# A fixed pattern of steps in the first layer, joint pair copies, and normalisation ahead of gathers

**Trace summary.** One profiled execution on the slowest core, in us unless ns is written; L12 is line 12 of the kernel. 1 busy time (PEld: TensorE's weight loads), 2 busy tenths in 40 slices (PEclk: granted clock), 3 DMA queues, 4 the chain that ended last, 5 costly groups with the idle time before them and its releaser, 6 DMA issues. The chain is left out here.

```text
span 603.4 us, 16985 instructions; the slowest of 8 cores (584.1 to 603.4 us)
## 1 busy us (share of the span) xinstructions
PE 504.6 (84%) x6988; PEld 443.1 (73%) x6988; DVE 391.2 (65%) x535; ACT 355.9 (59%) x594; POOL 252.8 (42%) x244
## 2 busy tenths in 40 slices
PE   0489788789769999799999999983859997999996
PEld 0378667568657888587887888873748996799995
DVE  4545766866856878567887878675946868444430
ACT  2344465466655687667878787866534448344443
POOL 5456667555535767546676767670000000000000
PEclk9988999989988999989999999996888999899999
DMA  6464564565553645955454535430399388494000
GB/s 126 82 131 100 117 119 109 115 132 117 113 108 84 104 111 95 229 127 105 104 107 112 116 97 107 104 59 16 96 300 327 72 169 284 120 336 157 0 1 1
DMA packets 89542, 74.08 MB, mean 123 GB/s; under 512 B 62855, under 2 KB 79880, under 8 KB 87224
## 3 DMA queue, kind: packets, MB, share of 16 engines
q1 hardware_dynamic: 79736, 62.79, 43.9%
q10 hardware_dynamic: 7968, 8.39, 4.5%
q0 software_dynamic: 1760, 1.81, 1.9%
HBM read 47.96 MB, written 8.07 MB: 93 GB/s over the span
## 5 line engine op out<-in xcount | busy, mean ns | idle before, releaser
L336 POOL TENSOR_TENSOR m_diag<-m,minus_diag 117x468 fp32r<-117x468 f32 x152 | 163.3, 1084 | 132.4 <-DVE m L649 130.5
L539 PE MATMUL psS<-q_heads,q_bd 128*117 128x156 f32 x1032 | 181.6, 313 | 15.9 <-DMA q_heads<-q_rows 8.0
L539 PEld LDWEIGHTS psS<-q_heads,q_bd 128*117 128x117 f32 x1032 | 159.5, 190 | 27.4 <-ACT e_sb L707 11.5
L649 DVE TENSOR_REDUCE m<-psS 117x12 f32<-117x468 f32 x172 | 106.5, 625 | 74.2 <-PE psS L539 57.5
L970 PE MATMUL ps<-xT,w_part 128*128 128x256 f32 x960 | 127.7, 294 | 20.2 <-DVE w_part L897 17.9
L970 PEld LDWEIGHTS ps<-xT,w_part 128*128 128x128 f32 x960 | 122.3, 199 | 25.7 <-DVE w_part L897 18.7
L707 ACT ACTIVATE e_sb<-psS 117x468 f32<-117x468 f32 x172 | 91.7, 563 | 57.4 <-PE psS L548 36.2
L548 PE MATMUL psS<-m_diag,ones_block 117*117 117x468 f32 x172 | 85.0, 494 | 15.4 <-POOL m_diag L336 14.8
L893 ACT ACTIVATE w_part<-w_ring 128x1280 fp32r<-128x1280 f32 x32 | 40.7, 1272 | 64.3 <-PE ps L970 53.4
L897 DVE TENSOR_TENSOR w_part<-w_ring,w_part 128x1280 fp32r<-128x1280 f32 x32 | 47.7, 1491 | 46.5 <-ACT w_part L893 46.4
L357 ACT ACTIVATE v_sb<-psP,is_sample 117x512 f32<-117x512 f32 x99 | 60.8, 685 | 21.3 <-PE psP L297 20.8
(11 more groups left out here) (63 smaller groups left out, 398.2 us busy)
## 6 DMA issues: line engine op xcount, KB each, us to landing
q_heads<-q_rows SPq DMA_DIRECT2D x132, 78.0 KB
w_ring<-in_dnn_w SPq DMA_DIRECT2D x8, 1280.0 KB, 11.4
w_ring<-in_att_w SPq DMA_DIRECT2D x8, 1280.0 KB, 13.5
q_rows<-qr ACTq DMA_DIRECT2D x66, 117.0 KB
q_bd<-q_rows SPq DMA_DIRECT2D x99, 78.0 KB
o_dense<-o_back SPq DMA_DIRECT2D x186, 39.0 KB
w_ring<-x SPq DMA_DIRECT2D x19, 117.0 KB
wide<-x SPq DMA_DIRECT2D x19, 117.0 KB
```

The source lines that it names most:

```text
L336: engine.tensor_tensor(m_diag[:, b % RING], m[:, b % RING, :].unsqueeze(2).to_broadcast([T, HEADS, F]), minus_diag[0:T, :].unsqueeze(1).to ...
L539: last = nc.tensor.matmul(psS[0:T, b % RING, j * HC:(j + 1) * HC], q_bd[u % Q_RING][:, hf, g].rearrange("p s f -> p (s f)"), q_heads[u % Q ...
L649: nc.vector.tensor_reduce(m[:, b % RING, :], psS[0:T, b % RING, 0:HALF * HC].rearrange("p (h f) -> p h f", h=HEADS), AX_X, ALU.max).then_i ...
```

**Timings so far.**

| | before |
|---|---|
| time, median of 3 runs | 604.98 us (601.52 to 614.27) |
| profiled execution: its time, its span | 605.2 us, 603.4 us (core 5, the slowest; 584.1 to 603.4) |
| busy: TensorE, VectorE, ScalarE, GpSimd | 504.6, 391.2, 355.9, 252.8 us |
| mean of one scores matmul (three per bank), L539 | 313 ns |
| mean of one shift matmul, L548 | 494 ns |
| granted TensorE clock, 50 to 100, 100 to 150, 150 to 200 us | 0.97, 0.97, 0.90 |
| granted TensorE clock, 200 to 250, 250 to 300, 300 to 350 us | 1.00, 0.93, 1.00 |
| TensorE busy in each of these six stretches of 50 us | 42.59, 40.42, 39.44; 47.11, 44.46, 47.21 us |

**Reference program.**

```python
dense_part = dense_input[:, :, None] * dense_embed[None]
sparse_part = sparse_embed[jnp.arange(N_SPARSE)[None, :], sparse_input]
all_input = jnp.concatenate([dense_part, sparse_part], axis=1).reshape(b, -1)
...
for i in range(ATT_LAYERS):
    att = _interact(att, att_wq[i], att_wv[i], att_wr[i])
# in _interact:
q = jnp.einsum('bfe,oe->bfo', x, wq).reshape(b, f, H, d)
v = jnp.einsum('bfe,oe->bfo', x, wv).reshape(b, f, H, d)
scores = jnp.einsum('bihd,bjhd->bhij', q, q) / d ** 0.5
attn = jax.nn.softmax(scores, axis=-1)
out = jnp.einsum('bhij,bjhd->bihd', attn, v).reshape(b, f, e)
return jax.nn.relu(out + jnp.einsum('bfe,oe->bfo', x, wr))
...
return jax.nn.sigmoid(linear_out + dnn_out + att_out).squeeze()
```

**Modification.** In the first layer (`starting` units) the values now always go in the step of the transposes and behind them, the projection always two steps later; the spread of the values on ScalarE moves from one step behind the values to two. In the later layers the high split moves to four steps ahead of the projection and the low split to three. Pair copies take two chunks at once, after every second chunk. On GpSimd, the normalisation is issued ahead of the step's gather.

```diff
@@ -239,10 +239,11 @@
                 out=xt[c % XT_RING][:, n % GATHERS, :], out_offset=None, in_=a["table"],
                 in_offset=bass.IndirectOffsetOnAxis(ap=rows[:, n:n + 1], axis=0)).then_inc(gathered[c % XT_RING], 16)
 
-        def pair_chunk(sp, c):
+        def pair_chunks(sp, c, last):
+            src = x_all[:, c:last + 1].rearrange("p c g s f -> p (c g s f)")
             for half in range(2):
-                copy_pair(sp, x_pair[half], x[c].rearrange("p g s f -> p (g s f)"), half, PACK * filled[c] // 2,
-                          PACK * G4 * c, F, x_paired[c % 2])
+                copy_pair(sp, x_pair[half], src, half, PACK * (G4 * (last - c) + filled[last] // 2),
+                          PACK * G4 * c, F, x_paired[c // 2 % 2])
 
         def write_q(act, u):
             for hf in range(HALVES):
@@ -415,10 +416,12 @@
 
 
         starting = lambda u: u + 2 < CHUNKS
-        values_at = lambda u: (start(u) + 2 if starting(u) else start(u + 1) - 6) // HALF // 2 * 2
-        turn_at = lambda u: (start(u) + 0) // HALF // 2 * 2
-        project_at = lambda u: (start(u) + (10 if starting(u) else 0)) // HALF // 2 * 2
-        split_at = lambda u: turn_at(u) + 1 if starting(u) else project_at(u) - (2 if u + 2 != CHUNKS else 1)
+        turn_at = lambda u: start(u) // HALF // 2 * 2
+        values_at = lambda u: turn_at(u) if starting(u) else (start(u + 1) - 6) // HALF // 2 * 2
+        spread_at = lambda u: values_at(u) + (2 if starting(u) else 1)
+        high_at = lambda u: turn_at(u) + (1 if starting(u) else -4)
+        low_at = lambda u: high_at(u) + 1
+        project_at = lambda u: turn_at(u) + (2 if starting(u) else 0)
         add_at = lambda u: -(-start(u) // HALF) + 1
         mixed_at = lambda u: -(-(start(u + 1) + 2 * HALF) // (2 * HALF)) * 2 + 1
         first_slot = -2
@@ -479,7 +482,7 @@
                 act.wait_ge(res_added, k + 1)
                 if first(k):
 
-                    act.wait_ge(x_paired[k % 2], PAIR * (k // 2 + 1))
+                    act.wait_ge(x_paired[k // 2 % 2], PAIR * (k // 4 + 1))
                 act_relu(act, x[k % X_RING], x_relued)
 
         def await_heads(engine):
@@ -520,10 +523,10 @@
 
                             sp.wait_ge(s_done, -(-start(j - Q_RING + 1) // HALF))
                         read_q(sp, j)
-                    if j < CHUNKS:
+                    if j < CHUNKS and (j % 2 == 1 or j == CHUNKS - 1):
                         sp.wait_ge(x_taken, j + 1)
                         sp.wait_ge(x_dense, j + 1)
-                        pair_chunk(sp, j)
+                        pair_chunks(sp, j - j % 2, j)
                     if u in (15, 16):
                         load_w0(sp, a, w_ring, w0_in, u - 15)
 
@@ -578,11 +581,6 @@
                                 e_sb[:, k // HALF % E_RING, k % HALF * QUADS + q, :], start=True, stop=True)
                     if due:
                         last.then_inc(mix_done, len(due))
-                    u = at(b, values_at)
-                    if u is not None and 0 <= u + 1 < units:
-
-                        pe.wait_ge(qr_copied, 2 * min(u + (2 if starting(u) else 3), units))
-                        pe_values(pe, u + 1, layer(u + 1))
                     u = at(b, project_at)
                     if u is not None and u + 2 < units:
 
@@ -603,6 +601,11 @@
                             pe.wait_ge(qr_copied, 2 * c)
                         pe.wait_ge(gathered[c % XT_RING], GATHER * (c // XT_RING + 1))
                         pe_turn(pe, c)
+                    u = at(b, values_at)
+                    if u is not None and 0 <= u + 1 < units:
+
+                        pe.wait_ge(qr_copied, 2 * min(u + (2 if starting(u) else 3), units))
+                        pe_values(pe, u + 1, layer(u + 1))
 
             @block.vector
             def _(dve):
@@ -660,7 +663,7 @@
                         if u:
                             dve.wait_ge(normed, u)
                         dve_turn_mixed(dve)
-                    u = at(b - 1, split_at)
+                    u = at(b, low_at)
                     if u is not None and u + 2 < units:
                         dve.wait_ge(x_high, u + 3)
                         dve_low(dve, u + 2)
@@ -684,10 +687,10 @@
                         if b >= RING:
                             pool.wait_ge(shifted, b - RING + 1)
                         diagonal(nc.gpsimd, b, diag_pool)
+                    if b < heads_cut:
+                        pool_heads(pool, b)
                     for n in late[b:b + 1]:
                         gather_one(pool, n)
-                    if b < heads_cut:
-                        pool_heads(pool, b)
 
             @block.scalar
             def _(act):
@@ -707,7 +710,7 @@
                         nc.scalar.activation(e_sb[:, k % E_RING].rearrange("p h f -> p (h f)"),
                                              psS[0:T, k % RING, 0:HALF * HC], ACT.Exp, scale=SCALE) \
                           .then_inc(exp_done, 1)
-                    u = at(b - 1, values_at)
+                    u = at(b, spread_at)
                     if u is not None and 0 <= u + 1 < units:
                         act.wait_ge(v_done, 2 * (u + 2))
                         if u + 1 >= V_RING:
@@ -720,7 +723,7 @@
                     if u is not None and u + 2 < CHUNKS:
                         act.wait_ge(x_turned, u + 3)
                         act_take(act, u + 2)
-                    u = at(b, split_at)
+                    u = at(b, high_at)
                     if u is not None and u + 2 < units:
                         if u + 2:
 
@@ -844,7 +847,7 @@
             q = part % Q
             if n == 0 and part == 0:
                 for k in range(2):
-                    act.wait_ge(x_paired[k], PAIR * len(range(k, CHUNKS, 2)))
+                    act.wait_ge(x_paired[k], PAIR * len(range(k, -(-CHUNKS // 2), 2)))
             if n == 1 and part < Q:
                 act.wait_ge(att_paired[q], 16 * (2 - q))
             for k, to, c in pieces_of(part):
```

**Forecast.** The prediction took TensorE to set the pace, in layer 1 also waiting for other engines. It summed 605 - 5 - 1 + 3 = 602 us, less about 1 us for the clock: 601 us, 8 times in 10 between 590 and 609 us.

**Outcome.** The kernel now needs 1.6% more time.

The changed kernel takes 612.11 us (median of 10 runs, 606.97 to 616.86) against 602.98 us for the kernel before (10 runs). The ratio is 1.0159 with a 95% interval of 1.0113 to 1.0205: it is slower, and whether by more than 2% the interval leaves open.

What follows compares the result with a forecast made beforehand.

Steps and rivals of the forecast that it cites:

- The later layers, forecast at +3 us: Layers 2 and 3: ScalarE's earlier high split follows a projection and delays an exponential, ten times about 0.3 us, 3 us lost.
- The first layer, forecast at -5 us: Layer 1: projections two banks earlier in two chunks of three start the query round trip sooner, recovering 5 us of TensorE's query waits.
- -1 for the copies and the normalisation: Layer 1: joint pair copies free the SyncE queue and the normalisation no longer stands behind a gather; 1 us together, estimated.
- -1 for the clock: Fewer pauses keep the granted clock, 0.90 between 150 and 200 us, a little higher; about 1 us gained.
- the waits for the split input, put at nothing net: Layer 1: low split ready sooner, but nine projections follow transposes by two steps and newly wait for the spread; nothing net.
- The other side, named at 619 us: ScalarE's new waits cost 1.5 us each and nine projections stall 1 us each, about 619 us; slower given 0.08.
- The projections' new stall for the spread of the values: Layer 1: all nine projections newly wait for the values' spread; counted within nothing net, 1 us each on the other side.

**Why the prediction was wrong.**

It forecast 601 us, a small gain, and the kernel took 612.11 us, slower by 1.59%. The main cause is the early low split of layers 2 and 3 on VectorE. The change moves the two splits of the projection's input there to four steps (high, on ScalarE) and three steps (low, on VectorE) ahead of the projection. With both put back, and all the rest of the change kept, the kernel took 593.98 us (0.9885 of the kernel before, run beside it); with only the low split put back, 598.51 us (0.9924). Moved alone in the kernel before, the splits made it 616.78 us (1.0227). Below, a point is a hundredth of the time before, about 6 us.

Point by point:

- **The later layers, forecast at +3 us.** This is the step that failed. It priced ScalarE alone: the high split behind a projection of its own step, ten times 0.3 us. It did not price VectorE, whose low split moves up with the high one and then stands in front of reductions that every bank needs. The term measured 2.74 points, about 16.5 us of 603. Of it, 2.35 points (14 us) go with the early low split. In the trace of the kernel before, TensorE's largest wait of these layers hung on VectorE's reductions, by way of GpSimd's diagonals (slowest core, 205 to 350 us):

```profile
PE psS L548 <- POOL m_diag L336: 5.0, 5, 3.3
```

- **What it is about the early low split.** One candidate is the wait: one step behind an early high split VectorE finds that split unfinished, its wait there grew from 8.6 to 23.0 us on core 1, and in one place a reduction started 2.73 us after its scores had ended, behind the low split and an addition. The others are the early place itself and the longer duration that the low split has there. With the low split two steps ahead instead of three the kernel took 601.65 us (1.0017), so the third step is worth 1.42 points and the second 0.93. But in layer 3, at a granted clock of 1.00, the layer took 108.8 us with two steps, without any such wait on core 1, 109.1 us with three, and 103.0 us with both splits put back. How the loss divides between the wait, the place and the duration stays open.
- **The size of ScalarE's own part.** High splits early and low splits late gave 0.9924, against 0.9885 with both late: 0.39 points, about 2.4 us. The two intervals (0.9885 to 0.9962, 0.9845 to 0.9925) overlap, and on core 1 layers 2 and 3 grew by more, from 217.3 to 221.5 us, so the size is not settled; a forecast of 3 us is in line with both. The idea that meeting a projection is what costs is not borne out: the lead in the twelve units in which no projection is met cost 1.44 points, in the other ten 1.30.
- **The first layer, forecast at -5 us, with -1 for the copies and the normalisation and -1 for the clock.** With the later splits put back, the rest of the change gives 0.9885, about -6.9 us. The sum came out, but not by the rows that it was made of, and that is luck. On average over the eight cores TensorE's wait for query rows in layer 1 fell by 3.7 us (5.7 to 2.0) in place of 5. The wait for the diagonals, which the forecast did not name, fell by 5.1 (7.8 to 2.7), and the waits for the split input, put at nothing net, and for the gathers and the exponentials, not named, rose by 5.5 together (10.0 to 15.5). The first exponential starts 1.4 us earlier on average over the eight cores (38.4 to 37.0), and layer 1 is 8.7 us shorter on cores 4 to 7 (149.3 to 140.6), where the granted clock rose too (0.92 and 0.93 before, 0.94 to 0.99 then), but not on cores 0 to 3 (139.2 and 139.9). How much belongs to the pattern, to the pair copies, to the order on GpSimd or to the clock was not tried.
- **The other side, named at 619 us.** By its own terms (ten waits of 1.5 us and nine stalls of 1 us in place of the 3 us) it comes to 622 us. Its direction came true and its causes did not. ScalarE's waits are there in the size named, seven of 1.6 us on average behind projections on core 1 (11.3 us), but they stayed (11.9 us) when the low split was put back and the time fell to 598.51 us. The projections' new stall for the spread of the values shows as 0.6 us in sum at most on cores 0 to 3.

**What to carry to other kernels.**

When a step is moved earlier, follow every engine that moves with it, not only the one whose work looks dear: an instruction that stands early on an engine which works in order holds up all that is queued behind it, by its wait and by its own time. Here the low split on VectorE carried 2.35 of 2.74 points, and the high split on ScalarE, which alone had been priced, 0.39. Room between a producer and its consumer takes the wait away, but not the cost of the early place: with two steps between the two splits the whole kernel gained 1.42 points, but in layer 3, where the wait was gone, the layer was as long. Where the input is already there before its user, moving it earlier has nothing to gain and only the queue to lose: in the later layers of the kernel before, TensorE showed no wait for the split input on core 1.

**What the runs showed of the hardware that was not expected.**

The low split itself grew longer where it was put early. Mean duration over a kernel, from the profile page of the slowest core (ns after the busy time), first in the changed kernel:

```profile
L323 DVE TENSOR_TENSOR x_part<-x,x_part 64x468 fp32r<-64x468 f32 x66 | 51.5, 780 | 32.1 <-ACT x_part L317 27.1
```

With the later splits put back:

```profile
L323 DVE TENSOR_TENSOR x_part<-x,x_part 64x468 fp32r<-64x468 f32 x66 | 44.5, 674 | 15.2 <-ACT x_part L317 10.5
```

With the low splits two steps ahead:

```profile
L323 DVE TENSOR_TENSOR x_part<-x,x_part 64x468 fp32r<-64x468 f32 x66 | 61.0, 924 | 5.1 <-ACT x_part L317 3.7
```

In the changed kernel eleven of the 66 low splits of core 1 last 1.17 to 1.32 us where most take 0.64, and each of the eleven overlaps a diagonal on GpSimd. Eight of them ran beside a diagonal which was itself longer (1.37 to 1.42 us where most take 0.97); the second of the pair below is one. Timeline of core 1 after:

```profile
357.89 1.97 DVE L323 TENSOR_TENSOR x_part<-x,x_part 64x468 fp32r<-64x468 f32 x2
357.94 1.42 POOL L337 TENSOR_TENSOR m_diag<-m,minus_diag 117x468 fp32r<-117x468 f32 x1 [2.51 <-DVE m L652]
```

The Trainium skill, "SBUF — State Buffer", section "Terms", says that VectorE and GpSimd arbitrate for one shared port pair, held exclusively for a whole instruction. Both instructions being longer while they overlap agrees with a shared port. No run here isolates it. It is not the only carrier of the loss: two steps ahead the low splits are longest, 924 ns, and the kernel is faster than with three. In layer 3, where it is as slow as with three and VectorE does not wait for the high split, it is a candidate.
